# Both halves' products in a row on TensorE, and the y weights last on VectorE, in a deformable-convolution loop

## The diff under test

On TensorE the products of the second half (`rows_sum(q, 1)`) are issued before the group sum of the previous chunk and the projection, instead of after them. On VectorE the two multiplications of the second half are issued before the y weights of the chunk two ahead, instead of after them. The residual stays between the multiplications of the two halves. No instruction is added or removed.

```diff
@@ VectorE @@
                 times_tent_x(q, 0, 1)
                 if chunks[q][1] == TURN_AT and chunks[q][0]:
                     residual(chunks[q][0] - 1)
+                times_tent_x(q, 1, 0)
+                times_tent_x(q, 1, 1)
                 if q + AHEAD < len(chunks):
                     tent_y(q + AHEAD)
-                times_tent_x(q, 1, 0)
-                times_tent_x(q, 1, 1)
                 if q in LOGIT_AT:
                     best_logit(LOGIT_AT[q])
@@ TensorE @@
                 rows_sum(q, 0)
                 if q + AHEAD < len(chunks):
                     replicate(q + AHEAD, 0)
+                rows_sum(q, 1)
                 if q >= 1:
                     columns_sum(q - 1)
                 if b and k == TURN_AT:
                     project(b - 1)
-                rows_sum(q, 1)
                 if q + AHEAD < len(chunks):
                     replicate(q + AHEAD, 1)
```

## The computation

```python
def _grid_sample_nhwc(img, grid):
    B, Hi, Wi, Cc = img.shape
    gx = (grid[..., 0] + 1.0) * (Wi * 0.5) - 0.5
    gy = (grid[..., 1] + 1.0) * (Hi * 0.5) - 0.5
    x0 = jnp.floor(gx)
    y0 = jnp.floor(gy)
    wx1 = gx - x0
    wy1 = gy - y0
    ...
    return tap(x0, y0, (1 - wx1) * (1 - wy1)) + tap(x0 + 1, y0, wx1 * (1 - wy1)) + tap(x0, y0 + 1, (1 - wx1) * wy1) + tap(x0 + 1, y0 + 1, wx1 * wy1)
...
sampled = _grid_sample_nhwc(img, grids)
m = mask.reshape(n, H * W, G, P).transpose(0, 2, 1, 3).reshape(n * G, H * W, P)
out = (sampled * m[..., None]).sum(2)
out = out.reshape(n, G, H * W, GC).transpose(0, 2, 1, 3).reshape(n, H, W, C)
return out @ w_out + b_out
```

## Where the time went without the edit

| quantity | value |
|---|---|
| median of 3 runs | 375.0 us (373.86 to 375.72) |
| profiled execution | 376.53 us, its span 374.5 us |
| TensorE matmul busy | 323.6 us (86%) |
| VectorE busy | 253.7 us (68%) |
| ScalarE busy | 167.0 us (45%) |
| GpSimd busy | 150.1 us (40%) |
| granted TensorE clock, mean | 0.954 |
| L662, multiplication by x weights, x160 | mean 626 ns |
| L655, y weights, x40 | mean 637 ns |
| L1199, three groups of 160 matmuls | busy 42.6, 33.2 and 32.8 us |
| L1211, group sum, x320 | busy 40.6 us |
| waits of group sums for ScalarE's copies (L1001), 68 to 222 us | 1.7 + 1.7 us |

### Profiler output for the unedited kernel

One profiled execution on the slowest core, in us unless ns is written; L12 is line 12 of the kernel. 1 busy time (PEld: TensorE's weight loads), 2 busy tenths in 40 slices (PEclk: granted clock), 3 DMA queues, 4 the chain that ended last, 5 costly groups with the idle time before them and its releaser, 6 DMA issues.

```text
span 374.5 us, 6198 instructions
## 1 busy us (share of the span) xinstructions
PE 323.6 (86%) x2252; PEld 216.2 (58%) x2252; DVE 253.7 (68%) x489; ACT 167.0 (45%) x327; POOL 150.1 (40%) x176
## 2 busy tenths in 40 slices
PE   8299478898999989888788776989998999999896
PEld 8247243434444433444333334867897999979876
DVE  4945739887879878787965665333759943464686
ACT  1227264775657576665758512003204603086120
POOL 9803357696847558384878746000000000000000
PEclk9689758999999999999999899899999999999999
DMA  5512110000000101980000004000000000000000
GB/s 170 178 38 20 53 59 2 1 33 26 25 26 2 57 3 46 122 93 2 2 3 2 0 0 162 0 0 2 1 2 0 2 2 0 2 1 2 0 3 28
DMA packets 23711, 10.92 MB, mean 29 GB/s; under 512 B 20929, under 2 KB 21953, under 8 KB 23425
## 3 DMA queue, kind: packets, MB, share of 16 engines
q1 hardware_dynamic: 23681, 10.53, 11.7%
HBM read 8.03 MB, written 2.49 MB: 28 GB/s over the span
## 4 chain that ended last, share of the span: by engine, by line
PE 54%; DVE 28%; ACT 10%; issue 7%; POOL 1%; DVEq 0%; ACTq 0%; POOLq 0%
PE PS L1199 10%; PE PS L1211 9%; DVE prod L662 6%; PE PS L1405 5%; PE PS L1183 4%; DVE mhat L655 4%; PE PS L1110 3%; PE PS L1283 3%; DVE u_lo L837 3%; PE PS L1132 3%; ACT rows L975 2%; PE PS L1467 2%; PE PS L1227 2%; DVE xn_pad L546 2%; PE PS L1504 1%
## 5 line engine op out<-in xcount | busy, mean ns | idle before, releaser
L662 DVE SCALAR_TENSOR_TENSOR prod<-tent_x,PS 128x512 f32<-128x512 f32 (+1 forms) x160 | 92.5, 626 | 3.4 <-PE PS L1199 2.0
L988 ACT ACTIVATE tent_x<-PS 128x512 f32<-128x512 f32 (+1 forms) x80 | 44.4, 555 | 49.8 <-PE PS L1185 49.2
L477 POOL TENSOR_SCALAR tent_x<-tent_x 128x512 f32<-128x512 f32 (+1 forms) x80 | 45.9, 581 | 47.7 <-ACT tent_x L988 45.9
L1211 PE MATMUL PS<-prod,deform 128*32 128x512 f32 (+1 forms) x320 | 40.6, 580 | 15.7 <-DVE prod L662 11.8
L655 DVE SCALAR_TENSOR_TENSOR mhat<-PS,above 128x512 f32<-128x512 f32 (+1 forms) x40 | 25.5, 637 | 36.2 <-PE PS L1185 35.8
L481 POOL TENSOR_TENSOR mhat_lo<-mhat,mhat_hi 128x512 fp32r<-128x512 f32 (+1 forms) x40 | 47.7, 1193 | 3.5 <-ACT mhat_hi L995 0.2
L1110 PE MATMUL PS<-idle 128*128 128x128 f32 x360 | 47.4, 287 | 1.0 <-POOL idle L453 1.0
L1110 PEld LDWEIGHTS PS<-idle 128*128 128x128 f32 x360 | 45.1, 201 | 3.4 <-issue 2.2
L1199 PE MATMUL PS<-mhat_hi,img_hi 64*128 64x512 f32 (+1 forms) x160 | 42.6, 498 | 0.6
L1183 PE MATMUL PS<-rows,tables 56*128 56x512 bf16 (+1 forms) x80 | 30.8, 385 | 9.9 <-ACT rows L975 5.1
L1199 PEld LDWEIGHTS PS<-mhat_hi,img_hi 64*128 64x128 f32 x160 | 17.3, 191 | 37.8 <-issue 18.2
(11 more groups left out here) (287 smaller groups left out, 561.7 us busy)
## 6 DMA issues: line engine op xcount, KB each, us to landing
taps<-taps_dram SPq DMA_DIRECT2D x16, 120.0 KB, 4.2
cblock<-cblock_dram SPq DMA_DIRECT2D x1, 1585.5 KB, 6.6
mix<-mix_dram SPq DMA_DIRECT2D x1, 1462.0 KB, 6.0
taps_dram<-taps_half SPq DMA_DIRECT2D x4, 256.0 KB, 2.1
taps_dram<-taps_half SPq DMA_DIRECT2D x4, 224.0 KB, 2.2
deform<-deform_dram SPq DMA_DIRECT2D x1, 788.5 KB, 6.9
img<-m_plus_dram SPq DMA_DIRECT2D x1, 512.0 KB
img<-m_minus_dram SPq DMA_DIRECT2D x1, 512.0 KB
```

Of the source, the lines that this page charges most:

```text
L477: nc.gpsimd.tensor_scalar(tent, tent, -1.0, 1.0, ALU.mult, ALU.add).then_inc(tent_ready, 1)
L662: V.scalar_tensor_tensor(prod[:, q % 2, 2 * k + half, 0:w], tent_x[:, q % NBUF, half, 0:w], 0.0, PS[:, SUM + 2 * k + half, 0:w], ALU.max, ...
L988: A.activation(tent_x[:, q % NBUF, half, 0:w], PS[:, REP_X, 0:w], ACT.Abs).then_inc(dist_x_ready, 1)
L1211: last = M.matmul(PS[c * C:(c + 1) * C, ACC, 0:w], d_("pick_g"), prod[:, q % 2, c, 0:w], start=(k == 0), stop=(k == NCH - 1))
```

## Forecast, written ahead of the run

The prediction took TensorE to bound the sampling loop. Its terms, -8.7 - 2 + 10 = about -1 us and another 0.5 us off, led to a forecast of 373.5 us, range 367 to 379.

## Measured

The edit cost 1.6% of the run time.

The changed kernel takes 381.05 us (median of four runs, 380.88 to 381.78); the kernel before 375.24 us. The ratio is 1.0165, with a 95% interval of 1.0134 to 1.0195. It is slower by some 6 us, and outside the predicted range. In two of the kernels further down the profiled execution ran far slower than the others (506.92 us with TensorE's part alone, 1009 us with the y weights early at the turn), so that for these two only times are given: medians and ratios of the other three executions.

A forecast was written before the change was run, and what follows sets the result against it.

The forecast's parts named there:

- TensorE bounds the loop, so only its gaps can be won or lost: Deformable sampling loop, about 68 to 222 us: TensorE busy 36.69 of 40 us, VectorE 32.32, so only TensorE's gaps can be won.
- The group sums' waits go: Loop's group sums: nearly all of 8.7 us waiting for products goes, and 2 of 3.4 us waiting for ScalarE's accumulator read.
- the prediction's own way to the other side: Four images with tap matmuls: nothing won, each turn costs 1.4 us or more, 379 us; slower by over 0.5%: 0.25.
- The turn gives back 1.4 us each: Third chunk of an image: TensorE's wait of 0.41 us becomes some 1.8; seven images make 7 x 1.4 = 10 us.
- The heavy fourth chunk gets 0.5 us better: Fourth chunk: VectorE's extra work now stands behind everything TensorE wants, taking another 0.5 us off.

## Looking back

### Why the prediction was wrong

The forecast was 373.5 us, with a range of 367 to 379; measured were 381.05. (Its terms, -8.7 - 2 + 10 - 0.5 from 375.0, give 373.8.) The loop works through 40 chunks, five per image. In each, TensorE replicates coordinates, multiplies the image rows by the y weights (the products) and sums over the groups; VectorE makes the y weights and multiplies the products by the x weights; ScalarE splits off the y weights' high part and makes the x weights. The third chunk of an image is the turn: there the previous image is projected, VectorE adds its residual, and ScalarE copies the next image's rows.

**The main cause.** VectorE's residual waits for TensorE's projection. The change puts the projection about 0.9 us later, behind the second half's products, and puts two multiplications (1.28 us) between the residual and the y weights. ScalarE splits the y weights and only then copies the next image's rows, and TensorE's next replication needs those rows. It waited 0.4 to 0.6 us for them before and 1.4 to 1.6 us after, six times (3.5 us in total became 9.2); in three of the six the clock was at half behind the wait. With ScalarE's rows copy alone put ahead of the split the kernel took 368.6 us, 1.8% under the kernel before instead of 1.65% over it; with the y weights alone put back ahead of the multiplications, in the third chunks only, it took 369.9 us; with the projection alone put back it took 372.4 us. Any one link broken undoes the loss.

**TensorE bounds the loop, so only its gaps can be won or lost: half right.** The idle times of its groups changed by +5.9 us in sum, and the time by +5.8. But its busy time moves too, and agrees before and after by luck. From the first multiplication by x weights to the end of the last projection, for the kernel before, the changed kernel, and the changed kernel with the rows copied first (stretch, length, then TensorE's busy us; the granted clock is the third number from the end):

```profile
52.07:227.65 175.58, 152.14 (x1121) 68.95 (x1121) 135.80 (x259) 108.63 (x207) 117.29 (x141) 0.97 0.13 24
50.62:232.36 181.74, 152.07 (x1121) 70.37 (x1121) 141.62 (x259) 108.34 (x207) 117.44 (x141) 0.95 0.13 23
50.39:219.46 169.07, 147.48 (x1121) 69.06 (x1121) 141.41 (x259) 108.02 (x207) 117.43 (x141) 0.98 0.16 26
```

The idle time of this stretch, its length less the busy time, is 23.4, 29.7 and 21.6 us. The same matmuls were busy 4.6 us less where the rows were copied first. In the changed kernel some 4.3 us of slow clock (below) fill that up again, so that only the gaps seem to have changed.

**The group sums' waits go: right, but the step that took them as won was wrong.** They fell from 15.7 to 1.0 us in the whole kernel. The prediction booked 10.7 us of that as gain. In its place new waits came in the same chunks. Between 68 and 232 us the group sums' waits fell by 13.1 us, and other waits, outside the turn, grew by 11.1 us, 7.3 of them for the x weights (0.6 us before and 7.9 after); net TensorE won 2.0 us of idle time. The second image, at full clock throughout, shows it. In us from one chunk's first multiplication on VectorE to the next one's, first to fifth chunk ("rows first" is the changed kernel with ScalarE's rows copy ahead of the split):

```
            1st   2nd   3rd   4th   5th    sum
before      3.38  5.38  3.78  6.63  2.54   21.71
changed     4.02  4.55  4.84  7.15  2.53   23.09
rows first  4.01  4.54  4.85  5.87  2.53   21.80
```

With the rows wait gone, an early image is merely even with the kernel before. So the prediction's own way to the other side, that nothing is won in the four images with tap matmuls while the turns cost their time, is what happened there: the second to fifth image took 21.6 to 21.7 us each before, 23.0 to 24.5 changed, and 21.5 to 21.8 with the rows copied first. The gain lies mainly in the last two images, where no softmax, no splitting of a later image's points and no tap matmul is left: from the first multiplication of the seventh image to the last one of the loop 41.9 us before, 38.8 changed, 36.2 with the rows copied first. Of these 5.7 us the last image alone has 5.1, and it holds the one stretch at half clock that the kernel before has behind 60 us in its loop (209 to 213 us). In all, the kernel with the rows copied first is about 7 us faster than the kernel before (0.0184 x 375 us); that is what the change is worth with the rows wait out of it. It is less idle time (1.8 us in the loop) and less busy time (4.7 us), and how much of the second comes from the one slow stretch, and how much from matmuls that follow each other more closely, was not separated.

**The turn gives back 1.4 us each: right in size, but the clock was missing.** From the end of the projection to the next replication the prediction had 3.8 us, and the trace has 3.8. It took all of the new idle time as a rows wait, 0.41 us becoming 1.8. That wait went from 0.6 to 1.6, and the transposes, which need the bank that the residual frees, now wait the other 0.44 us. Together that is 1.4 us, at six turns and not seven, since the first image has no image before it to project: 5.7 + 2.7 = 8.4 us instead of 10. Put at nothing was the clock. Its three drops in the loop made their fourth chunks 1.3 to 1.6 us longer (8.53, 8.84 and 6.33 us, against 7.2 and 7.2 in images without a drop, and 4.95 with idle matmuls in the wait), 4.3 us together. With the wait behind the products filled by idle matmuls and the clock at full through those chunks, the kernel took 378.1 us, 0.5% over the kernel before.

The steps that failed are these two: a gain of 10.7 us from the group sums, of which 2.0 us of idle time were left, and no term for the clock, which took 4.3. From the kernel with the rows copied first, which wins about 7 us over the kernel before, to the changed kernel, the rows wait grows by 7.9 us (1.3 to 9.2) and the clock takes 4.3: 12.2 us, of 12.5 measured by the medians. So the 7 us are turned into a loss of 6. The transposes wait 2.7 us in both, and are no part of that difference.

The granted clock (the third number from the end) of the stretch behind such a wait, in the changed kernel:

```profile
159.90:163.30 3.40, 3.40 (x18) 0.91 (x16) 1.29 (x2) 1.09 (x2) 0.62 (x1) 0.50 0.76 94
```

TensorE stood idle 0.44 us and 1.6 us shortly before, then ran this stretch at 0.50 of full speed, the lower of its two levels. The Trainium skill, TensorE: Matmul & The Clock Gate, section "What's actually happening", gives two levels for this clock, 1.2 and 2.4 GHz, and says that how busy TensorE has been decides between them; the trace agrees, with 0.50 and 1.00 and a group sum of 1.93 us against 1.07.

**The heavy fourth chunk gets 0.5 us better: not borne out.** The prediction held that VectorE's softmax work would stand behind everything that TensorE wants. The group sum's wait of 0.62 us behind that chunk went, but TensorE now waits 0.7 us for the x weights and 0.35 us at the next replication. In the changed kernel:

```profile
164.99 1.01 ACT L975 ACTIVATE rows<-PS 98x1024 bf16<-98x1024 bf16 x1
...
165.89 0.59 ACT L983 ACTIVATE above<-PS 128x512 f32<-128x512 f32 x1
166.37 0.60 ACT L988 ACTIVATE tent_x<-PS 128x512 f32<-128x512 f32 x1
...
167.11 0.37 PE L1183 MATMUL PS<-rows,tables 56*128 56x512 bf16 x1 [0.72 <-ACT tent_x L988]
```

ScalarE's own row of work (rows, the relu of the y weights, x weights) ends only at 166.97, and TensorE's next replication starts at 167.11. No run changed this row by itself. The Trainium skill, PSUM — Partial Sum Buffer, section "Engine vs sequencer instructions", calls ScalarE's, VectorE's and GpSimd's queues strict FIFO; the trace agrees: in the changed kernel the rows copy, which needs nothing from the y weights, started at 158.65, behind their high part (158.12), and moving it ahead in ScalarE's queue took 12.5 us away.

**The two halves of the change.** TensorE's new order alone, with VectorE's order as before, took 373.3 us (ratio 0.9905), VectorE's alone 406.2 us (1.0758). The first is the better part, even with the late projection. Adding VectorE's part to it costs 1.0165 - 0.9905 = 2.6%, about 10 us (7.8 by the medians).

What stays open: what each of the fourteen waits for the x weights would be worth was not measured, since no run changed them; and the 4.3 us of the clock are read from chunk lengths, while the runs with idle matmuls gained 3.0 us by the medians and 4.5 by the ratios.

### What to carry to other kernels

When two instructions change places in a pipeline with a turn in it (a projection, a residual, the next image's input), follow the rare chunk through every engine to the instruction that the bottleneck engine needs next: here one chunk in five decided the sign. Waits that end at one instruction are not all gain when they go, since a second chain may have been hidden behind them; list the next one before booking the saving. And price a new wait of 1.5 us on TensorE with the clock that may fall behind it.

### What the runs showed of the hardware that was not expected

The clock was at half behind waits of 1.4 to 1.6 us in half of the cases: three of the six turns of the changed kernel. The length of the wait does not tell them apart: 1.49, 1.61 and 1.40 us with a drop, 1.49, 1.61 and 1.61 without. With five idle matmuls in each wait none of the six had a drop in the profiled run.

A small VectorE multiplication of 128 x 144 (L636, in the softmax of a later image) took 0.31 us before in seven of its eight executions and 1.27 us in seven of eight after. In the changed kernel it now falls under GpSimd's low part of the y weights:

```profile
165.12 0.31 DVE L635 TENSOR_TENSOR mxy<-mxy,soft_r 128x144 f32<-128x144 f32 x1
165.16 1.40 POOL L481 TENSOR_TENSOR mhat_lo<-mhat,mhat_hi 128x512 fp32r<-128x512 f32 x1
...
165.46 1.27 DVE L636 TENSOR_TENSOR mxy<-mxy 128x144 f32<-128x144 f32 x1
```

It ends at 166.73, just behind GpSimd's 166.56, while a multiplication of the same size one line earlier, begun just before GpSimd's, took 0.31 us. The Trainium skill, SBUF — State Buffer, section "SBUF: two separate sides", says that the two engines share a port pair as an exclusive lock, which a VectorE instruction with two inputs from that memory can lose to GpSimd for a whole instruction; the trace agrees, with 1.27 us here and 0.31 us where no GpSimd instruction was under way. It is not the cause of the loss: the kernel with the rows copied first has the same 1.27 us and is the fastest of all.
